# First cross-attention chunk: two score tiles in two bank pairs, late keys spread by GpSimd, next keys ahead of the turns, third tiles projected ahead of the values

### Which function is being tuned?

```python
def _L0_xattn_ref(q, latent_kv, Wq, Wkv_expand, Wout):   # 16 heads of 16
    qp = q @ Wq.T
    kv = latent_kv @ Wkv_expand.T
    k, v = jnp.split(kv, 2, axis=-1)
    ...
    scores = jnp.einsum('bhqd,bhkd->bhqk', qh, kh) * inv_sqrt_d
    scores = jnp.where(causal, scores, jnp.finfo(scores.dtype).min)
    attn = jax.nn.softmax(scores, axis=-1)
    out = jnp.einsum('bhqk,bhkd->bhqd', attn, vh)
    return out.transpose(0, 2, 1, 3).reshape(b, sq, H) @ Wout.T

x = x + _L0_xattn_ref(_layernorm(x, axis=-1), ctx_512, L0_xattn_Wq, L0_xattn_Wkv_expand, L0_xattn_Wout)
x = x + _L0_attn_ref(_layernorm(x, axis=-1), ...)
x = x + _L0_ffn_ref(_layernorm(x, axis=-1), ...)
```

### What was edited?

For chunk 0 only, the second score tile goes to banks 6 and 7, and so doesn't wait for the first tile's subtraction; the third and fourth keep banks 0 and 1 (and the third waits for the subtraction of the first, the first values for that of the second). GpSimd instead of VectorE clears the block-diagonal values, and it spreads the late half of chunk 0's keys from `kraw`, where ScalarE now copies them once instead of writing four scaled copies. The keys of chunk 1 are projected before the first probabilities are turned. GpSimd takes chunk 1's reciprocal root, and waits for its rows to be normalised, after weight piece 0 instead of after piece 1. In chunks 0 to 2, the first tile of a chunk is projected, in its third step, ahead of the weighing of the second tile's values instead of behind it.

```diff
--- before.py
+++ after.py
@@ -224,6 +224,7 @@
         p1_ke0 = sem("p1_first_half_k_in_sbuf")
         p1_kbd = [sem(f"p1_block_diagonal_k_ready{i}") for i in range(2)]
         p1_ke = sem("p1_k_in_sbuf")
+        p1_kl = sem("p1_late_keys_spread")
         p1_ve = sem("p1_v_in_sbuf")
         p1_s = sem("p1_scores_ready")
         p1_mx = sem("p1_max_ready")
@@ -310,6 +311,9 @@
 
         x_d = x.rearrange("(t p) c -> p t c", p=P)
         out_d = out.rearrange("(t p) c -> p t c", p=P)
+
+        def score_banks(c, j):
+            return 6 if c == 0 and j == 1 else 0
 
         def has(c, o):
 
@@ -499,12 +503,24 @@
                 pool.wait_ge(ready, 1)
                 two = slice(2 * half, 2 * half + 2)
                 nc.gpsimd.tensor_tensor(rstd[:, 0, two], veps[:, 0, two], power[:, 0:2], ALU.pow).then_inc(done, 1)
+            pool.wait_ge(p1_hn, CT)
+            nc.gpsimd.memset(vbd[:, :, :, :, :], 0.0).then_inc(s_vone, 1)
+            pool.wait_ge(s_vone, 1)
+            nc.gpsimd.memset(vbd[0:SQ, :, :, 0, XD:XV], 1.0).then_inc(s_vone, 1)
+            pool.wait_ge(s_vone, 2)
+            nc.gpsimd.memset(vbd[SQ:P, :, :, 1, XD:XV], 1.0).then_inc(s_vone, 1)
+            pool.wait_ge(s_vone, 3)
+            pool.wait_ge(p1_ke, 1)
+            for h in range(HQ):
+                nc.gpsimd.tensor_scalar(kbd[:, 0, CB // 2:CB, :, h, :], kraw[:, CB // 2:CB, :, :], own[:, h:h + 1], 0.0,
+                                        ALU.mult, ALU.add).then_inc(p1_kl, 1)
+            pool.wait_ge(p1_kl, HQ)
             for c in range(CHUNKS):
                 for i in range(CHUNK_PIECES):
                     if i == 1 and c + 1 == CHUNKS:
                         pool.wait_ge(p2_hn, CT)
                     split(c * CHUNK_PIECES + i)
-                    if i == (1 if c == 0 else 0) and c + 1 < CHUNKS:
+                    if i == 0 and c + 1 < CHUNKS:
                         inv_root(0, c + 1, max(2 * c, 1) + 1)
                         pool.wait_ge(p1_hn, (c + 2) * CT)
                     if i == 3 and c == 1:
@@ -609,6 +625,8 @@
 
             def k_front(c):
                 act.wait_ge(p1_k, c + 1)
+                if c == 1:
+                    act.wait_ge(p1_kl, HQ)
                 if c >= 2:
                     for half in range(2):
                         act.wait_ge(p1_kbd[half], (c - 1) * OCT * 16)
@@ -620,7 +638,7 @@
                 if has(c, -1):
                     act.wait_ge(p1_o, c * CT)
                 else:
-                    act.wait_ge(s_vone, 2)
+                    act.wait_ge(s_vone, 3)
                 for e in range(2):
                     rows = slice(e * SQ, (e + 1) * SQ)
                     last = nc.scalar.copy(
@@ -690,7 +708,8 @@
             k_heads(0, 4, early, (2, 3)).then_inc(p1_ke0, 1)
             first_q(0, p1_q0, p1_qe0)
             first_q(1, p1_q, p1_qe)
-            k_heads(0, 4, late, range(HQ)).then_inc(p1_ke, 1)
+            nc.scalar.copy(kraw[:, late, :, :].rearrange("p b m k -> p m b k"),
+                           bank(4, 2).rearrange("p (m b k) -> p m b k", m=KD, b=CB)[:, :, late, :]).then_inc(p1_ke, 1)
             v_front(0, banks=2)
             phase_1(0, True)
             for it in range(1, CHUNKS - 1):
@@ -920,7 +939,7 @@
                 for j in range(CT):
                     n, i = c * CT + j, j % 2
                     s = sc_sb[:, i, :].rearrange("p (h k) -> p h k", h=XH)
-                    ps = bank(0, 2).rearrange("p (h k) -> p h k", h=XH)
+                    ps = bank(score_banks(c, j), 2).rearrange("p (h k) -> p h k", h=XH)
                     dve.wait_ge(p1_s, n + 1)
                     nc.vector.tensor_reduce(small[:, i, :], ps, AX.X, ALU.max).then_inc(p1_mx, 1)
                     dve.wait_ge(p1_mx, n + 1)
@@ -992,10 +1011,6 @@
             dve.wait_ge(s_const, 16 * 3)
             nc.vector.tensor_copy(causal_bf[:, :].rearrange("p (h k) -> p h k", h=OCT),
                                   causal[:, :].unsqueeze(1).to_broadcast([P, OCT, SQ])).then_inc(s_set_dve, 1)
-            nc.vector.memset(vbd[:, :, :, :, :], 0.0).then_inc(s_vone, 1)
-            dve.wait_ge(s_vone, 1)
-            nc.vector.memset(vbd[0:SQ, :, :, 0, XD:XV], 1.0)
-            nc.vector.memset(vbd[SQ:P, :, :, 1, XD:XV], 1.0).then_inc(s_vone, 1)
             phase_1(0, True)
             for it in range(1, CHUNKS - 1):
                 phase_1(it, True)
@@ -1293,7 +1308,7 @@
                 if has(c, o - 1):
                     pe.wait_ge(p1_pe, n)
                 else:
-                    pe.wait_ge(p1_ve, 1)
+                    pe.wait_ge(p1_ke, 1)
                 for g in range(OCT):
                     last = transpose(psum[:, 4 + g // 4, (g % 4) * P:(g % 4 + 1) * P],
                                      sc_sb[:, o % 2, g * P:(g + 1) * P], ident[:, :])
@@ -1306,6 +1321,8 @@
                     pe.wait_ge(p1_ve, c + 1)
                 if has(c, o - 1):
                     pe.wait_ge(p1_on, n)
+                elif c == 0:
+                    pe.wait_ge(p1_sh, 2)
                 for g in range(OCT):
                     for e in range(2):
                         last = nc.tensor.matmul(
@@ -1378,20 +1395,24 @@
                     n = c * CT + j
                     if j == 0 and c == 0:
                         pe.wait_ge(p1_qe0, 1)
-                    elif j == 0 or (j == 2 and c == 0):
+                    elif j == 0 or (j == 1 and c == 0):
                         pe.wait_ge(p1_qe, c + 1)
                     if j == 0 and c == 0:
                         pe.wait_ge(p1_ke0, 1)
                     elif j == 2 and c == 0:
-                        pe.wait_ge(p1_ke, 1)
+                        pe.wait_ge(p1_kl, HQ)
                     elif j % 2 == 0:
                         pe.wait_ge(p1_kbd[j // 2], c * OCT * 16)
-                    if has(c, j - 1):
+                    if has(c, j - 1) and c == 0 and j == 2:
+                        pe.wait_ge(p1_sh, 1)
+                    elif has(c, j - 1) and not (c == 0 and j == 1):
                         pe.wait_ge(p1_sh, n)
+                    sb = score_banks(c, j)
                     for r in range(2):
                         rows = slice(r * SQ, (r + 1) * SQ)
                         for e in range(2):
-                            nc.tensor.matmul(psum[e * SQ:(e + 1) * SQ, r, :], ident_bf[rows, rows], causal_bf[rows, :],
+                            nc.tensor.matmul(psum[e * SQ:(e + 1) * SQ, sb + r, :], ident_bf[rows, rows],
+                                             causal_bf[rows, :],
                                              start=True, stop=False, skip_group_check=True)
                     for m in range(KD):
                         for r in range(2):
@@ -1399,7 +1420,7 @@
                             for e in range(2):
                                 b = 2 * j + e
                                 last = nc.tensor.matmul(
-                                    psum[e * SQ:(e + 1) * SQ, r, m * HQ * SQ:(m + 1) * HQ * SQ],
+                                    psum[e * SQ:(e + 1) * SQ, sb + r, m * HQ * SQ:(m + 1) * HQ * SQ],
                                     qT1[rows, m, b * SQ:(b + 1) * SQ],
                                     kbd[rows, c % 2, b, m, :, :].rearrange("p h k -> p (h k)"), start=False, stop=True,
                                     skip_group_check=True)
@@ -1407,13 +1428,16 @@
                     if c == 0 and j == 0:
                         pe.wait_ge(s_wv, 16 * 2 * KD)
                         v_front(0, banks=2)
+                    if c == 0 and j == 1:
+                        pe.wait_ge(p1_ve, c + 1)
+                        k_front(c + 1)
                     if has(c, j - 2):
                         transpose_o(c, j - 2)
                     if has(c, j - 1):
                         transpose_probs(c, j - 1)
                     if j == 0 and has(c, -1):
                         v_front(c)
-                    if j == 1 and more:
+                    if j == 1 and more and c:
                         pe.wait_ge(p1_ve, c + 1)
                         k_front(c + 1)
                     if j == 2 and more:
@@ -1429,9 +1453,11 @@
                         if j == 2:
                             pe.wait_ge(s_pieceused, N_Q_K_V)
                         k_front_2(0, j - 2, banks=2)
+                    if j == 2 and more:
+                        project(c, j - 2)
                     if has(c, j - 1):
                         attend(c, j - 1)
-                    if has(c, j - 2):
+                    if has(c, j - 2) and not (j == 2 and more):
                         project(c, j - 2)
 
             spare = on_sb[:, 0, :].bitcast(BF16)
@@ -1467,7 +1493,6 @@
             first_q(0, p1_lo0, p1_q0)
             first_q(1, p1_lo, p1_q)
             pe.wait_ge(s_set_dve, 3)
-            pe.wait_ge(s_vone, 2)
             phase_1(0, True)
             for it in range(1, CHUNKS - 1):
                 phase_1(it, True)
```

### What does the profiler show before the change?

One profiled execution on the slowest core, in us unless ns is written; L12 is line 12 of the kernel. 1 busy time (PEld: TensorE's weight loads), 2 busy tenths in 40 slices (PEclk: granted clock), 3 DMA queues, 4 the chain that ended last, 5 costly groups with the idle time before them and its releaser, 6 DMA issues.

```text
span 487.4 us, 11066 instructions
## 1 busy us (share of the span) xinstructions
PE 469.6 (96%) x4631; PEld 382.5 (78%) x4640; DVE 387.4 (79%) x792; ACT 209.7 (43%) x316; POOL 198.5 (41%) x190
## 2 busy tenths in 40 slices
PE   8799999999999999999999999999999999998994
PEld 3576766777788888888898888888888988775563
DVE  4777787675888887878988678899677798899994
ACT  3666555551662231222232333234143323568884
POOL 4333426170001299999640400041400014527895
PEclk9999999999999999999999999999999999999999
DMA  4734333520330011111000000000000000000111
GB/s 118 198 58 140 69 85 87 133 88 1 119 121 1 3 43 45 44 44 55 1 1 2 1 1 1 1 1 1 2 1 1 1 1 1 0 2 33 34 44 66
DMA packets 21345, 20.14 MB, mean 41 GB/s; under 512 B 9136, under 2 KB 17200, under 8 KB 21296
## 3 DMA queue, kind: packets, MB, share of 16 engines
q1 hardware_dynamic: 20832, 18.98, 13.4%
q10 hardware_dynamic: 464, 0.46, 0.4%
HBM read 15.76 MB, written 2.10 MB: 37 GB/s over the span
## 4 chain that ended last, share of the span: by engine, by line
PE 81%; POOL 5%; issue 3%; DVE 3%; SPq 2%; ACT 2%; DMA 2%; ACTq 0%; POOLq 0%; DVEq 0%
PE psum L1245 10%; PE psum L1247 9%; PE psum L1246 9%; PE psum L1507 7%; PE psum L1612 7%; PE psum L1509 6%; PE psum L1511 6%; PE psum L1494 6%; PE psum L391 6%; PE psum L1532 3%; PE psum L1311 2%; PE psum L1333 2%; SPq L426 2%; PE psum L1401 2%; PE psum L1577 2%
## 5 line engine op out<-in xcount | busy, mean ns | idle before, releaser
L1507 PE MATMUL psum<-wo_hi,oT_hi 128*128 128x256 f32 x256 | 77.6, 303 | 0.0
L710 ACT CAST oT_hi<-psum 128x512 fp32r<-128x512 f32 x64 | 34.4, 589 | 95.4 <-PE psum L1494 95.4
L1511 PE MATMUL psum<-wo_hi,oT_lo 128*128 128x256 f32 x256 | 72.0, 281 | 0.0
L1509 PE MATMUL psum<-wo_lo,oT_hi 128*128 128x256 f32 x256 | 72.0, 281 | 0.0
L485 POOL TENSOR_TENSOR rstd<-veps,power 128x4 f32<-128x4 f32 (+1 forms) x11 | 13.8, 1256 | 101.0 <-DVE mv L861 94.1
L814 ACT CAST pT_hi<-psum 128x512 fp32r<-128x512 f32 x32 | 18.8, 588 | 79.3 <-PE psum L391 79.3
L1507 PEld LDWEIGHTS psum<-wo_hi,oT_hi 128*128 128x128 f32 x256 | 48.1, 188 | 4.6
L1245 PE MATMUL psum<-hT_hi,wq_hi 128*128 128x512 f32 x128 | 51.3, 401 | 0.3 <-DVE kT L907 0.3
L913 DVE TENSOR_TENSOR qT_sb<-psum,cosq 128x512 f32<-128x512 f32 x64 | 43.7, 683 | 8.8 <-PE psum L1247 8.6
L1246 PE MATMUL psum<-hT_hi,wq_lo 128*128 128x512 f32 x128 | 50.1, 391 | 0.0
L1247 PE MATMUL psum<-hT_lo,wq_hi 128*128 128x512 f32 x128 | 50.0, 391 | 0.0
(11 more groups left out here) (159 smaller groups left out, 1139.4 us busy)
## 6 DMA issues: line engine op xcount, KB each, us to landing
stage<-a_wq SPq DMA_DIRECT2D x8, 256.0 KB, 3.3
stage<-a_wo SPq DMA_DIRECT2D x8, 256.0 KB, 2.6
wgv<-f_wgvT SPq DMA_DIRECT2D x4, 512.0 KB, 3.7
stage<-f_wgvT SPq DMA_DIRECT2D x8, 256.0 KB, 2.6
out<-xres SPq DMA_DIRECT2D x16, 128.0 KB, 1.7
xres<-x SPq DMA_DIRECT2D x3, 512.0 KB, 4.6
kbd<-kraw SPq DMA_DIRECT2D x48, 32.0 KB, 2.2
wdown<-f_woutT SPq DMA_DIRECT2D x4, 256.0 KB, 4.1
```

The costliest lines, as they stand in the source:

```text
L710: nc.scalar.copy(o_rows(oT_hi, s, e), bank(4 + e).rearrange("p (t h q) -> p t h q", t=2, h=GH)).then_inc(p2_oh, 1)
L1507: nc.tensor.matmul(y, oT_hi[:, s, h, cs], wo_hi[:, a, :], start=a == 0 and t % 2 == 0, stop=False, skip_group_check=True)
L1509: nc.tensor.matmul(y, oT_hi[:, s, h, cs], wo_lo[:, a, :], start=False, stop=False, skip_group_check=True)
L1511: last = nc.tensor.matmul(y, oT_lo[:, s, h, cs], wo_hi[:, a, :], start=False, stop=a == AH - 1, skip_group_check=True)
```

### How fast was the old version?

| | us |
|---|---|
| median of 3 runs | 487.9 (487.8 to 488.16) |
| the profiled execution's own time | 489.19 |
| its span in the profile | 487.4 |
| TensorE busy in the span | 469.6 (96%) |
| VectorE busy | 387.4 (79%) |
| ScalarE busy | 209.7 (43%) |
| GpSimd busy | 198.5 (41%) |
| granted TensorE clock | 0.999 of full speed |

### What happened to the run time?

About level: a run takes 0.42% more time than it did.

| | before | after |
|---|---|---|
| median, us | 487.94 (487.28 to 489.08, 6 runs) | 490.21 (487.89 to 491.2, 6 runs) |
| span of the profiled execution, us | 487.4 | 485.9 |
| its own time, us | 489.19 | 487.89 |
| TensorE busy, us | 469.6 | 469.6 |

The ratio is 1.0042, 95% interval 1.0026 to 1.0059: the change makes the kernel slower by 0.4%. The profiled execution is the fastest of the six, so its trace doesn't show the whole loss; two things have to be kept apart in it. First, its span is 1.5 us shorter than that of before although its work isn't: the row of the output stores begins at 439.94 us against 439.84 us, and its last issue ends at 484.11 against 484.01 us. The rest (1.8 us here, 3.4 us before) is behind the last issue, where the change does nothing. Second, its clock is 0.999, while four of the six runs have 0.995 or 0.996 and take 490.2 to 491.2 us.

A forecast was written before the change was run, and what follows sets the result against it. TensorE, nearly always busy in chunk 0, would gain 1.2 us, but the chain of GpSimd, queue, pieces, root and normalising would eat that and add 0.8 us to 487.9: 488.6 us after rounding down, range 487.0 to 489.5 us.

The forecast's parts named there:

- 1.4 us for the spreading: Queue loading piece 3 starts spreading chunk 1's keys at about 27.5 us, 1.4 us later, after GpSimd's later split of piece 1.
- 0.8 us for chunk 2's rows: Chunk 2's reciprocal root, with 0.6 us of slack, comes 1.4 us later, so its rows are normalised 0.8 us later.
- the reckoned 25.2: Chunk 1's rows, which ended at 26.39 us, should be normalised near 25.2 us, before GpSimd splits weight piece 1.
- the sum: Whole kernel: TensorE's 1.2 us eaten by the wait, 0.8 us added to 487.9, rounded down for small fills: 488.6 us.
- waits of 1.3 and 1.7 us: TensorE's chunk 0 waits before the first score tile (zeroing values) and second (subtraction); the change was said to remove both.
- the 1.2 us: Chunk 0: with both score-tile waits removed, TensorE should run about 1.2 us earlier.
- The other side of the prediction: Piece 1 split soon enough, queue keeps its start, 1.2 to 1.6 us kept: 486.5 us; chance of over 0.2% faster 0.2.

### Why was the prediction wrong?

The forecast was 488.6 us, no change beyond 0.2%, with a range up to 489.5 us. The first six runs of the changed kernel had a median of 490.21 us, outside it; ten more, on another occasion, 488.87 us. On both occasions the kernel is slower than before, by 0.4 and 0.3% (ratios 1.0042 and 1.0028, both intervals above 1.001). Of the first six runs the two with a granted clock of 0.999 took 487.89 and 489.4 us, inside the range; the four with 0.995 or 0.996 took 490.2 to 491.2 us, all outside it.

**The main cause of the loss that came on both occasions: one wait of GpSimd delays the queue that spreads the keys and loads the weights, so that TensorE's lead is lost and about 1 us more.** The change lets GpSimd split weight piece 1 only after chunk 1's rows are normalised. In the trace of the changed kernel this split waited 3.01 us; the queue began to spread chunk 1's keys at 28.01 us against 26.13, chunk 2's rows waited 2.07 us for their reciprocal root and came at 50.35 us against 49.29. In a second trace they came at 50.73, and chunk 3's at 76.25 against 75.24 us. From chunk 3's low half (of its turned rows) on everything is fixed: between its start and that of the output stores lie 358.7 to 358.9 us in all eight traces taken: the kernel before, the changed one twice, and five variants of it. With GpSimd's old order alone put back the kernel took 488.23 us, ratio 1.0001 (0.9986 to 1.0016), and with the wait alone moved behind the split 488.17 us, ratio 1.0003 (0.9988 to 1.0017). Each interval reaches a little past 1.0012, where that of the ten later runs of the changed kernel begins; that both come back to the time before, and that the traces show the chain, carries the reading. The start of the output stores, one trace each, agrees: 439.84 us before, 439.94 and 440.88 us in the changed kernel, 439.46 us with the old order, and 439.85 us with the wait moved, in a run that had a low clock besides.

This was forecast, and nearly in size. The prediction said 1.4 us for the spreading (1.9 and 2.0 measured) and 0.8 us for chunk 2's rows (1.06 and 1.44 measured). It was a little low because chunk 1's rows were done at 25.48 us rather than at the reckoned 25.2, and the queue needed 0.5 us rather than 0.3 from the end of the split (27.54 us) to the first spreading transfer.

**The step that failed: the sum put TensorE's clock at nothing, because it took two waits in chunk 0 as removed.** The prediction had waits of 1.3 and 1.7 us go and reckoned that TensorE would run 1.2 us earlier. The lead came: TensorE begins chunk 1 at 36.28 us in one trace and 36.43 in the other, against 37.37. But the waits were moved, not removed: 1.1 us ahead of chunk 1's keys and 1.8 us ahead of the first weighing are new, and from 18 to 24 us TensorE is busy for 3.87 us, against 4.22 before. Both stood in the diff: chunk 1's keys are projected earlier in the order and still wait for the evicted values, and the first weighing needs the bank that the second score tile took, and so waits for that tile's subtraction. As time the moved waits were in the 1.2 us; what had no term was the clock behind them.

Behind these two gaps the granted clock falls in some runs. It was seen in one trace (the kernel with GpSimd's wait moved back): 1.00 from 20 to 22 us, 0.81 from 22 to 24, 0.50 from 24 to 26, which is the lower level, 1.2 GHz, and 0.83 from 26 to 28 us; a score tile took 1.92 us instead of 1.03, and TensorE lost 1.55 us there. A mean clock of 0.996 or less, the mark of such a dip in a run without a trace, came in 7 of 16 runs of the changed kernel, in 6 of 10 and 5 of 12 of the two kernels with GpSimd's part mended, in 1 of 10 with the second bank pair undone, in 4 of 31 and 2 of 23 of the kernel before, and in none of 21 where 12 throw-away matmuls filled the two gaps.

Such runs are the longer ones in every kernel that has both kinds: medians of 490.6 against 488.6 us in the first six runs of the changed kernel, 489.4 against 488.9 in the ten later ones, 488.6 against 487.9 with GpSimd's old order, 488.8 against 487.7 with its wait moved back, and 489.0 against 487.9 in the 31 runs of the kernel before.

The Trainium skill tells in "TensorE: Matmul & The Clock Gate", in the section "HAM oscillation — how this bites in real kernels", of a kernel in which waits of about 3 to 5 us between bursts of matmuls put the array back to half rate, so that the next burst starts cold. This trace agrees on the fall, with 0.50 and 1.92 us, but it came behind waits of 1.14 and 1.84 us, shorter than the page's.

The length of the gaps alone doesn't explain it. The kernel before has gaps of 1.28 and 1.73 us with 2.1 us of work between them, the changed one 1.15 and 1.84 us with 2.2 us between them; yet the low clock came in 6 of 54 runs of the one and in 7 of 16 of the other. What makes the later place worse isn't shown.

**Filling the gaps brought more once the queue was mended.** With the queue late it brought 0.4 us (488.87 to 488.46 us), within the noise of the two intervals. With GpSimd's wait moved back it brought 1.4 us (488.17 to 486.77 us). Mending GpSimd alone brought 0.7 us (488.87 to 488.17, with the medians of two occasions); both together 2.1 us. The traces fit two chains that meet ahead of chunk 3, TensorE's and the queue's, of which the later sets the end: in the filled kernel with the queue late chunk 2's rows still wait 2.02 us for their root. But it isn't shown that a low clock costs less while the queue is late: in the first six runs of the changed kernel, four at a low clock took 2.0 us more than the other two.

**The other side of the prediction came true only with both mended.** It named 486.5 us if piece 1 were split soon enough for the queue to keep its start. With that alone the time is 488.17 us; with the gaps filled too it is 486.77 us, ratio 0.997 (0.996 to 0.9981). Of the 1.2 to 1.6 us that the prediction credited to TensorE, 0.95 us show in the medians (487.72 us before on that chip), and 1.66 us at the start of the output stores in one trace. They hang on two conditions, of which the prediction saw one.

**Open.** Why the first six runs of the changed kernel are 1.3 us slower than the ten later ones isn't settled; a low clock came in four of six and in three of ten, and those of the first set took 490.2 to 491.2 us, those of the second 488.8 to 491.44 us. No run of the first set with a low clock has a trace. Nor does the mean clock account for the whole of the filling's 1.4 us: the seven unfilled runs with a clock above 0.996 have a median of 487.66 us, 0.9 us above the filled kernel's. Part of it may be the end behind the last store's issue, which differs from run to run: the three traced runs with a high clock and a long time (489.04, 489.19 and 489.68 us) have 3.4, 3.4 and 2.8 us there, the other five traces 1.7 to 1.8 us. How often the untraced runs have the long end isn't known. That the dip follows from the two gaps is shown by filling both; neither was filled alone, and the gaps of the kernel before weren't filled, so how much of the 486.77 us is owed to the change at all isn't known. GpSimd's spreading of the late keys, the earlier projection of chunk 1's keys and the new place of the first tile's projection weren't undone one by one.

### What carries over to other kernels?

When a buffer is added so that an early step needn't wait, look for the step that uses the new buffer's old owner: it inherits the wait. A lead on one engine was worth here what the slowest chain into the next meeting point allowed, so follow the queue and its helpers (who must finish before the next load is issued) as far as the engine itself. And don't take a gap that only moves for neutral: compare the mean clock of every run, for one trace may not hold the dip; here two gaps of nearly the same size, 3 us later in the program, came with a low clock in 7 of 16 runs instead of 6 of 54.

### What did the runs show of the hardware?

TensorE's clock fell to its lower level behind gaps of 1.14 and 1.84 us with 2.2 us of work between them (seen in one trace), and only in some runs of one and the same program (7 of 16 of the changed kernel show a mean clock of 0.996 or less). In half-microsecond windows of that trace, which is the kernel with GpSimd's wait moved back, the clock is 1.00 up to 23.0 us, 0.75 from 23.0 to 23.5, 0.50 from there to 26.5, 0.84 from 26.5 to 27.0 and 1.00 after. The kernel before, with a mean clock of 0.996 or less in 6 of 54 runs, has gaps of 1.28 and 1.73 us with 2.1 us of work between them; no trace shows where in those runs it fell. Sixteen spreading transfers of 32 KB took 10.4 to 11.6 us to issue on one queue in the eight traces, and from the issue of one 256 KB piece behind them to the start of its split it took 3.4 to 4.8 us (66.73 to 70.17 us in the filled kernel with GpSimd as changed, 65.55 to 70.32 in the kernel before), enough to hide the loss of 1 us in a single trace. The end behind the last store's issue took 1.7 to 1.8 us in five traces and 2.8, 3.4 and 3.4 us in three; that difference of up to 1.7 us is more than the effect studied.
